# A decoder layer's self-attention with fp32r operands in four row quadrants, host-laid inputs, and each step's matmuls in groups

## The edit

The inputs are laid out on the host (transposes, padding and concatenation), so the transposes of x, the context and the experts' weights on TensorE, and the DRAM round trip of q and k, are gone. q and k are projected by weights that hold each head's 8 columns three times in a quadrant of 32 rows; ScalarE adds the bias and VectorE or GpSimd subtract a masked high part, so that a quadrant holds high and low fp32r parts of a head in 24 rows, two more bringing the maximum. There are 18 such projections ("jobs"): 3 are finished by VectorE, 15 by GpSimd, and ScalarE waits for all 15 before the first exponential. Maximum tiles now take their heads in turn, and a step with maximum tiles issues both tiles first, then the weighted sums of the step before, then all four scores. Steps 54 to 63 have no maximum tiles. `hid_hi` and `hid_lo` have three buffers in place of four, and the projection of the first half moves from step 56 to step 38.

```diff
-PARTS = 3
-PAIRS = PARTS * D
-MROW = PARTS * PAIRS
+ROWS = 32
+QK_ROWS = 3 * D
+M_AT = QK_ROWS
+SC_ROWS = QK_ROWS + 2
+VW = D + 1
+OW = 32
-PROJ = (56, 9)
+PROJ = (38, 9)
@@ maximum tiles
 def max_tile_of(t):
     u, i = divmod(t, UT)
     half, g = divmod(u, NG)
-    return u, GH * g + i // HB, HB * half + i % HB
+    return half, g, i % GH, i // GH
+def score_head(n, i):
+    lead = max_tile_of(min(UT + LEAD + 2 * n, MAX_TILES - 1))[2]
+    return (lead + 1 + i) % GH
@@ gpsimd
+            for s, (kind, g, half) in enumerate(PROJECTED[FAST:]):
+                src = stage[:, s % STAGE, :]
+                pool.wait_ge(staged, s + 1)
...
+                    link(G.tensor_scalar(pool_high[:, :], src, mask(kind), None, ALU.mult))
+                    last = G.tensor_tensor(stack_slice(kind, g, half), src, pool_high[:, :].bitcast(f32), ALU.subtract)
+                last.then_inc(pool_made, 1)
@@ scalar
+            sc.wait_ge(pool_made, JOBS - FAST)
             for n in range(STEPS):
                 for hh in range(GH):
-                    i = CTX_CHUNKS + GH * n + hh
+                    i = GH * n + hh
                     sc.wait_ge(score_ready, i + 1)
...
-                    nc.scalar.activation(probs[:, n % 2, hh, :], score_bank(i), ACT.Exp, scale=SCALE).then_inc(score_done, 1)
+                    A.activation(probs[:, n % 2, score_head(n, hh), :], score_bank(i), ACT.Exp, scale=SCALE).then_inc(score_done, 1)
@@ tensor
             def weighted_sums(n):
...
-                pe.wait_ge(score_done, CTX_CHUNKS + GH * (n + 1))
+                pe.wait_ge(score_done, GH * (n + 1))
                 for hh in range(GH):
-                    last = mm(pv_bank[VW * hh:VW * (hh + 1), :], v_strip[:, kb, GH * g + hh, :], probs[:, n % 2, hh, :],
+                    last = mm(pv_bank[OW * hh:OW * hh + VW, :], v_strip[:, kb, GH * g + hh, :], probs[:, n % 2, hh, :],
                               start=(kb == 0), stop=(kb == KB - 1))
...
-                tiles = iter(max_tiles_at(n))
-                for hh in range(GH):
-                    scores(n, hh)
-                    if hh == 0 and kb == KB - 2 and u + 1 < UNITS:
-                        max_rows(u + 1)
-                    if hh == 2 and n:
-                        weighted_sums(n - 1)
-                    if hh < 2:
-                        for t in tiles:
-                            max_tile(t)
-                            break
+                if kb == KB - 2 and u + 1 < UNITS:
+                    max_rows(u + 1)
+                tiles = list(max_tiles_at(n))
+                if tiles:
+                    for t in tiles:
+                        stacks_ready(t)
+                        slot = vec_slot("max", t)
+                        max_half(slot, t, 0)
+                        max_half(slot, t, 1).then_inc(vec_ready, 1)
+                    if n:
+                        weighted_sums(n - 1)
+                    for i in range(GH):
+                        scores(n, i, None)
+                else:
+                    for i in range(GH):
+                        scores(n, i, None)
+                        if i == 1:
+                            weighted_sums(n - 1)
```

More of the change, by code:

```diff
@@ L45 @@
 MAX_STEPS = STEPS - UT // 2
+K_PART, Q_PART, V_PART = range(3)
+PROJECTED = ([(K_PART, 0, 0), (Q_PART, 0, 0), (K_PART, 0, 1),
+              (K_PART, 1, 0), (K_PART, 1, 1), (Q_PART, 1, 0), (V_PART, 0, 0), (V_PART, 0, 1)]
+             + [(kind, g, h) for g in (2, 3) for kind, h in ((K_PART, 0), (K_PART, 1), (Q_PART, 0))]
+             + [(Q_PART, g, 1) for g in range(NG)])
+FAST = 3
+JOBS = len(PROJECTED)
+STAGE = 9
+BEFORE_MAX = 2
 FB = F // P
 FR = F - FB * P
[L49 to L54, removed]
 XJ = FB + 1
 XA = 2 * XJ
-WARM_UP = 6
+CTX_LOADS = 5
+PER = FB // CTX_LOADS
+CTX_CHUNKS = -(-FB // 4)
 NEWTON = 3
 LAG = 4
-WT_CHUNKS = NE + NE // 2
-PROJ = (56, 9)
+FOUR_FROM = GH * MAX_STEPS
+SCORE_TILES = GH * STEPS
+PROJ = (38, 9)
 ACC = XJ + LAG
-WT_FIRST, WT_EVERY = 14, 5
+WT_FIRST = 16
 def max_tiles_at(n):
@@ L77, in max_tile_of, with vec_jobs, stacks_for, build @@
     half, g = divmod(u, NG)
-    return u, GH * g + i // HB, HB * half + i % HB
[L81 to L99, removed]
+    return half, g, i % GH, i // GH
+def vec_jobs():
+    for t in range(UT + LEAD):
+        if t == UT:
+            yield "max rows", 0
+        yield "max", t
+    for n in range(STEPS):
+        u, kb = divmod(n, KB)
+        if kb == 2 and u:
+            yield "attended", u - 1
+        if n == PROJ[0]:
+            yield "attended T", 0
+        if n == PROJ[0] + 1:
+            yield "projected", 0
+        if n == PROJ[0] + 6:
+            yield "x1", 0
+        if kb == KB - 2 and u + 1 < UNITS:
+            yield "max rows", u + 1
+        for t in max_tiles_at(n):
+            yield "max", t
+    yield "attended", UNITS - 1
+    yield "attended T", 1
+    yield "projected", 1
+    yield "x1", 1
+    for th in range(2):
+        yield "crossed", th
+        yield "x2", th
+        yield "logits", th
+VEC_AT = {job: n for n, job in enumerate(vec_jobs())}
+def score_head(n, i):
+    lead = max_tile_of(min(UT + LEAD + 2 * n, MAX_TILES - 1))[2]
+    return (lead + 1 + i) % GH
+def stacks_for(u):
+    half, g = divmod(u, NG)
+    kinds = [(Q_PART, g, half), (K_PART, g, 0), (K_PART, g, 1)]
+    return max(PROJECTED.index(k) for k in kinds) + 1 - FAST
+def build(nc, x_T_in, x_in, early, rest, late, ctx_T_in, ctx_in, ctx_rest_in, w13_in, w2_in, out):
     f32 = mybir.dt.float32
     f32r = mybir.dt.float32r
-    bf16 = mybir.dt.bfloat16
-    u32 = mybir.dt.uint32
     i32 = mybir.dt.int32
@@ L115, in sem, with over @@
             return stack.enter_context(nc.semaphore(name))
+        def over(name, shape, dt):
+            with ExitStack() as scope:
+                return sb(name, shape, dt, scope)
         ident = sb("ident", [P, P], f32)
@@ L126, in build @@
         norm_s = sb("norm_s", [P, 4, HB], f32)
[L127 to L130, removed]
+        acc_T = sb("acc_T", [P, HALF], f32)
+        x1a_hi = sb("x1a_hi", [P, HALF], f32r)
+        x1a_lo = sb("x1a_lo", [P, HALF], f32r)
+        ctx_hi = sb("ctx_hi", [P, FB + 1, C], f32r)
+        ctx_rows = over("ctx_rows", [P, FB, C], f32)
         ctx_lo = sb("ctx_lo", [P, FB, C], f32r)
+        ctx_rest = over("ctx_rest", [FR, C], f32)
@@ L132, in build @@
         rest_lo = sb("rest_lo", [FR, C], f32r)
         ctx_T_hi = sb("ctx_T_hi", [P, F], f32r)
-        unsplit = ExitStack()
-        ctx_T = sb("ctx_T", [P, F], f32, unsplit)
-        unsplit.close()
+        ctx_T = over("ctx_T", [P, F], f32)
         ctx_T_lo = sb("ctx_T_lo", [P, F], f32r)
[L138 to L142, removed]
@@ L143, in build @@
-        first.close()
-        x2_T = sb("x2_T", [P, 2, HALF], f32)
+        begin = ExitStack()
+        stage = sb("stage", [P, STAGE, HALF], f32, begin)
+        begin.close()
+        moe = ExitStack()
+        silu = sb("silu", [P, 3, HALF], f32, moe)
+        act = sb("act", [P, 4, HALF], f32, moe)
+        moe.close()
+        gelu = sb("gelu", [P, 2, HALF], f32)
+        hid = sb("hid", [P, 3, HALF], f32)
+        hid_hi = sb("hid_hi", [P, 3, HALF], f32r)
+        hid_lo = sb("hid_lo", [P, 3, HALF], f32r)
@@ L245, in build @@
         pre_bias = sem("pre_bias")
[L246 to L253, removed]
+        job_ready = sem("job_ready")
+        fast_split = sem("fast_split")
+        fast_made = sem("fast_made")
+        staged = sem("staged")
+        pool_made = sem("pool_made")
         vec_ready = sem("vec_ready")
@@ L296, in _ @@
         def _(sp):
[L298 to L312, removed]
@@ new lines, in _ @@
+            pool.wait_ge(x_here, 16)
+            pool.wait_ge(late_here, 16)
+            G.tensor_tensor(pre_norm[:, :, :], x_rows[:, :, :],
+                            bias_p.unsqueeze(1).broadcast_to([P, TB, C]), ALU.add).then_inc(pre_bias, 1)
+            for tri, n in ((lt4, 4), (lt8, NE)):
+                link(G.memset(tri[:, :, :], 1.0))
+                G.affine_select(out=tri[:, :, :], in_=tri[:, :, :], compare_op=ALU.is_ge, fill=0.0, base=-1,
+                                pattern=[[1, n], [-1, n]], channel_multiplier=0).then_inc(masks_made, 1)
@@ new lines, in _ @@
+            for c in range(CTX_CHUNKS):
+                a, b = 4 * P * c, min(4 * P * (c + 1), F)
+                pool.wait_ge(ctx_T_here[min(b - 1, FB * P - 1) // (PER * P)], 16)
+                pool.wait_ge(ctx_T_here[min(a, FB * P - 1) // (PER * P)], 16)
+                link(G.tensor_copy(ctx_T_hi[:, a:b], ctx_T[:, a:b]))
+                G.tensor_tensor(ctx_T_lo[:, a:b], ctx_T[:, a:b], ctx_T_hi[:, a:b].bitcast(f32), ALU.subtract).then_inc(ctx_split, 1)
+            for c in range(CTX_CHUNKS):
+                a, b = 4 * c, min(4 * (c + 1), FB)
+                pool.wait_ge(ctx_here[(b - 1) // PER], 16)
+                pool.wait_ge(ctx_here[a // PER], 16)
+                link(G.tensor_copy(ctx_hi[:, a:b, :], ctx_rows[:, a:b, :]))
```

(176 more changed lines are left out.)

546 lines of the change are left out of this document (192 added, 354 removed).

## The computation

```python
N, C, H, D, F = 1024, 128, 16, 8, 6404
q, k, v = split(x @ qkv_w + qkv_b)                   # 16 heads of 8
a = softmax(q @ k.T * D ** -0.5) @ v                 # per head, 1024 x 1024
x = layernorm(x + a @ proj_w + proj_b)
h = gelu(x @ ctx.T) * (x @ ctx.T)                    # 1024 x 6404
x = layernorm(x + h @ ctx)
p = grouped_top2(softmax(x @ gate_w.T))              # 8 experts, 4 groups
x = layernorm(x + sum_e p[e] * ((silu(gate_e(x)) * up_e(x)) @ w2[e].T))
```

## Where the time went without the edit

| | |
|---|---|
| time, median of 3 runs | 535.74 us (533.64 to 924.61) |
| profiled execution, span | 532.6 us |
| TensorE busy | 446.6 us (84%) |
| VectorE busy | 374.1 us (70%) |
| ScalarE busy | 301.4 us (57%) |
| GpSimd busy | 133.8 us (25%) |
| chain that ended last | PE 66%, DVE 16%, issue 10%, DMA 5%, ACT 2% |

### One profiled run, no edit

The page is one execution under the profiler, slowest core; times in us unless marked ns, Lnnn a source line. Parts: engine busy times, 40 slices in busy tenths (PEclk is TensorE's granted clock), DMA queues, the critical chain, the costliest instruction groups (busy, mean ns, idle before and its releaser), DMA issues.

```text
span 532.6 us, 6690 instructions
## 1 busy us (share of the span) xinstructions
PE 446.6 (84%) x2331; PEld 260.1 (49%) x2331; DVE 374.1 (70%) x652; ACT 301.4 (57%) x543; POOL 133.8 (25%) x121
## 2 busy tenths in 40 slices
PE   6408100599999999999999989999999899999993
PEld 4303000122232323233234867887877776888883
DVE  3509300788888888888743989777897984868756
ACT  1502000177777777777799758887778676242220
POOL 9526200300000009100001954444433443000000
PEclk8858755599999999999999999999999999999998
DMA  4471221000000000000002300200000000000000
GB/s 158 114 197 62 91 78 81 12 1 2 1 1 2 1 1 2 1 1 2 2 2 61 98 0 2 79 1 1 1 1 1 1 0 2 1 0 2 1 20 20
DMA packets 9297, 14.67 MB, mean 28 GB/s; under 512 B 2501, under 2 KB 6857, under 8 KB 8977
## 3 DMA queue, kind: packets, MB, share of 16 engines
q1 hardware_dynamic: 9265, 14.26, 8.7%
HBM read 12.07 MB, written 2.10 MB: 27 GB/s over the span
## 4 chain that ended last, share of the span: by engine, by line
PE 66%; DVE 16%; issue 10%; DMA 5%; ACT 2%; SPq 1%; POOL 0%; DVEq 0%; ACTq 0%; POOLq 0%
PE psum L654 11%; PE psum L643 10%; PE psum L614 9%; DVE neg_max L918 6%; PE psum L833 5%; PE psum L733 3%; PE psum L734 3%; PE psum L746 3%; PE psum L735 3%; PE psum L747 3%; PE psum L748 3%; PE psum L818 3%; DMA q_stack<-kept_q 3%; PE psum L820 3%; PE psum L819 3%
## 5 line engine op out<-in xcount | busy, mean ns | idle before, releaser
L918 DVE TENSOR_REDUCE neg_max<-psum 128x1 f32<-128x1024 f32 x128 | 150.0, 1217 | 34.8 <-PE psum L614 34.1
L496 ACT ACTIVATE probs<-psum 128x512 f32<-128x512 f32 x256 | 138.4, 599 | 49.4 <-PE psum L643 48.2
L614 PE MATMUL psum<-k_stack,q_stack 128*128 128x512 bf16 x256 | 79.9, 397 | 24.5 <-DMA q_stack<-kept_q 17.1
L1120 DVE TENSOR_TENSOR hid<-gelu,psum 128x512 f32<-128x512 f32 (+1 forms) x102 | 69.1, 685 | 27.1 <-ACT gelu L522 22.7
L446 POOL TENSOR_TENSOR hid_lo<-hid,hid_hi 128x512 fp32r<-128x512 f32 (+1 forms) x51 | 66.5, 1304 | 82.5 <-ACT hid_hi L506 82.1
L643 PE MATMUL psum<-q_stack,k_stack 128*128 128x512 bf16 x256 | 86.4, 383 | 0.3 <-ACT probs L496 0.3
L506 ACT CAST hid_hi<-hid 128x512 fp32r<-128x512 f32 (+1 forms) x102 | 62.9, 616 | 18.8 <-DVE hid L1120 17.6
L522 ACT ACTIVATE gelu<-psum 128x512 f32<-128x512 f32 (+1 forms) x102 | 61.1, 599 | 16.8 <-PE psum L735 16.1
L654 PE MATMUL psum<-probs,v_strip 128*32 128x512 f32 x512 | 68.2, 605 | 0.2
L643 PEld LDWEIGHTS psum<-q_stack,k_stack 128*128 128x128 bf16 x256 | 20.8, 98 | 69.5 <-ACT probs L496 53.5
L614 PEld LDWEIGHTS psum<-k_stack,q_stack 128*128 128x128 bf16 x256 | 22.5, 99 | 59.4 <-DMA q_stack<-kept_q 17.3
(11 more groups left out here) (147 smaller groups left out, 642.4 us busy)
## 6 DMA issues: line engine op xcount, KB each, us to landing
ctx_rows<-in_ctx SPq DMA_DIRECT2D x5, 640.0 KB, 15.8
k_stack<-kept_k SPq DMA_DIRECT2D x1, 1728.0 KB
q_stack<-kept_q SPq DMA_DIRECT2D x3, 384.0 KB
w_rows<-in_L_ffn_w_weight SPq DMA_DIRECT2D x1, 1024.0 KB, 5.6
q_stack<-kept_q SPq DMA_DIRECT2D x3, 288.0 KB
kept_k<-k_parts SPq DMA_DIRECT2D x3, 256.0 KB, 2.9
kept_q<-q_parts SPq DMA_DIRECT2D x6, 128.0 KB, 5.8
k_stack<-kept_k SPq DMA_DIRECT2D x1, 576.0 KB
```

What stands on the lines that cost most here:

```text
L496: nc.scalar.activation(probs[:, n % 2, hh, :], score_bank(i), ACT.Exp, scale=SCALE).then_inc(score_done, 1)
L614: last = mm(slot[:, HALF * n:HALF * (n + 1)], q_stack[:, half, h, P * b:P * (b + 1)], k_stack[:, h, HALF * n:HALF * (n + 1)], start=True, ...
L918: V.tensor_reduce(neg_max[:, u, i:i + 1], slot, axis=AX.X, op=ALU.max, negate=True).then_inc(vec_free, 1)
L1120: V.tensor_tensor(hid[0:rows, k % 3, :], gelu[0:rows, k % 2, :], cross_bank(k)[0:rows, :], ALU.mult).then_inc(xa_hid, 1)
```

## Forecast, written ahead of the run

It took GpSimd's 15 jobs to bound the start and a loop of exponentials, sums and first score to bound the steps: 532.6 - 59 + 45 - 9 = 510 us span, about 513 as a time, range 494 to 556.

## Timing with the edit

Run time went up by 16.9%.

The changed kernel takes 625.48 us (median of 4 runs, 625.01 to 626.14) against 535.45 us for the kernel before (median of 4), a ratio of 1.169 (95% interval 1.166 to 1.171): 17% slower. The profiled execution has a span of 623.5 us. (One of the runs of before took 924.61 us; it is left out of the ratio.)

What follows compares the result with a forecast made beforehand.

Steps and rivals of the forecast that it cites:

- the step of 3.65 us: Attention steps with maxima: four exponentials 2.06, wait 0.15, sums 0.99, first score to its exponential 0.43; 54 steps make 197 us.
- the rival: Attention steps: TensorE's waiting lowers its clock to 1.2 GHz, a step takes 5.0 us, time about 587 us; slower given 0.20.
- the 2.2 of the sum: The ten attention steps without maxima: 2.2 us each, 22 us together, within the 228 us for the steps.
- The loop: Attention steps: sums wait for all four exponentials of the step before, scores stand behind them, nothing overlaps; 3.65 us a step.
- The start: Before the first exponential: DRAM round trip and transposes go, GpSimd's 15 jobs end near 43 us; gain about 59 us.
- The stages behind the steps: Cross stage after attention: twelve groups of four weight transposes go, 0.60 us each, with some switching 9 us gained; experts stay.

## Afterwards

### Why the prediction was wrong

The main cause of the measured outcome is TensorE's granted clock. With scores and maxima confined to a quadrant's 24 or 26 rows, it stays at 1.2 GHz through all 64 steps; when the same kernel contracts them over 128 rows and nothing else is changed but the exponentials' scale, it is back at 2.4 GHz in the second step and the kernel takes 535.5 us in place of 625.5. That is 90 us, the whole of the loss against before. The second cause is the grouped order, which costs 43 us in the kernel before at full clock (578.5 against 535.4) and 54 us in the changed one at half clock (625.5 against 571.1). The shorter start gives back 51. So even at 2.4 GHz the change is no gain, and the forecast of 513 us would have been 22 us too low: some 8 in the start, 10 in the steps and 5 behind them.

**The failed step: the step of 3.65 us, summed from durations at 2.4 GHz.** The sum had no term for the clock. The prediction took the sums (0.99) and the first score (0.43) from rows of before and forecast 513 us. Those durations hold only at the clock that they were taken at. In the changed kernel they are 1.83 and 0.83, a step is 4.78 us, and the 64 steps take 327.5 us where 228 were forecast.

**The reason given for the rival was wrong too.** The prediction did name a fall to 1.2 GHz as its way to the slow side (587 us), but put it down to TensorE waiting in every step, and gave slower only 0.20. Its 587 us is the forecast with 54 steps of 5.0 us, so it slowed only the steps with maxima; the ten without took 3.8 to 4.3 us, not the 2.2 of the sum. The runs speak against the reason: with the order of before put back, TensorE was busy for 65.00 of 65 us and the clock stayed 0.50; the kernel before with the grouped order waits in each step and keeps 1.00, and so does the changed kernel with 128 rows (TensorE busy for 59 of 65 us). The Trainium skill, in "TensorE: Matmul & The Clock Gate", section "What's actually happening", says that the gate goes by how busy TensorE has recently been. By that sentence the first of these would run at 2.4 GHz. The trace does not agree, and the measurement decides: being busy on record is not enough here; what counts as well is that the scores and maxima use all 128 rows and not a quadrant's, or what goes with that (see below).

**The loop was right.** The order makes exponentials and sums take turns. Forecast at full clock: 3.65 us a step (its terms add up to 3.63); measured with 128 rows: 3.63, and 3.55 in the kernel before with this order. VectorE's two maxima (2.36) hide in it, as said. 64 steps were forecast at 228 us; with the clock restored they took 238.3 (53.9 to 292.2). Of these 10 us, 4.6 are the ten steps without maxima at 2.66 and not 2.2, and 2.1 the first step, 5.74 us long (53.87 to 59.61) and at 1.2 GHz.

**The start was 8 us too good.** Forecast: 59 us gained; measured: 51.1. What ends last is indeed GpSimd's row of 15 jobs, but its multiply was priced by a cast of 0.65 us. The timeline of after shows what it takes:

```profile
11.39 1.56 POOL L378 TENSOR_SCALAR pool_high<-stage,early_w 128x512 fp32r<-128x512 f32 x1 [9.59 <-ACT stage L453]
13.04 1.27 POOL L379 TENSOR_TENSOR k_stack<-stage,pool_high 128x512 fp32r<-128x512 f32 x1
```

The next multiply starts at 14.41, so a job is 3.0 us, not 2.1; thirteen of them are 12 us more. The other two of the 15 make v and are one addition each, 2.61 us together and so 1.6 less than priced. The last job ends at 53.2, when the first exponential starts, in place of 43.

**The stages behind the steps gave 3 us, not 9.** From the last exponential to the end it is 242.8 us against 246.0. The twelve groups of four weight transposes are gone, but each was priced at its record of 0.60 us, with some switching. Matmul records overlap, and in the chain of the kernel before such a group stands with less:

```profile
370.60 0.44 PE psum L761 x4
```

By that, twelve are 5.3 us. Against it, the changed kernel is still at 1.2 GHz for the first 3.0 us of this stretch; at 2.4 GHz, with 128 rows, the stretch is 241.5 us. In all TensorE is busy in it for 227.7 us in place of 231.9 and idle for 15.1 in place of 14.1. ScalarE now also waits 9.1 us for sums before its copy to `hid_hi`, which fits three buffers in place of four, but TensorE's idle time grew by 1.0 only.

**What stays open.** More rows also means that the heads' matmuls no longer run side by side, so the experiment does not part "few rows" from "overlapping". It also set every exponential to 1, so the sums saw other values; the kernel before has 1.00 with its own values, but no run parts the two. How much full-row work is enough was not found: added full-array matmuls left the grouped order at 0.50 and moved the order of before back and forth between the two levels. The order of before together with 128 rows was not run in the changed kernel.

### What to carry to other kernels

Before summing a changed stage from rows of the old one, ask at which granted clock they were taken and whether the new matmuls fill the array as much: packing small contractions into row quadrants lets them run side by side, and here it came with half the clock, for everything else that runs between them too (1.83 us for the sums in place of 0.99). Read the program order on both engines as a loop: if the consumer's last output is needed before the producer's next input is made, the two durations add; one piece of the next group ahead of the wait opens it. And price an operation by a row of the same operation, not by its nearest relative.

### What the runs showed of the hardware

Matmuls in different row quadrants do overlap. In the steps of after that have no maximum tiles, four scores of 512 columns in four quadrants end within the time of one (timeline of after):

```profile
360.42 0.80 PE L600 MATMUL psum<-q_stack,k_stack 26*128 26x512 f32 x4
```

Here four take 0.80 us, and a single one of the same shape took 0.79 in the steps with maxima, both at 1.2 GHz. Two of 24 rows in one quadrant, the halves of a maximum tile, took 1.22 (grouped order with added work), so the second adds 0.43; by estimate four in one quadrant would take 2.08 us, and the quadrants make it 2.6 times as fast. The Trainium skill has 3.07 times for four row tiles in "TensorE: Matmul & The Clock Gate", section "Measured speedup vs the span model"; the records here agree that they overlap, with ends that are modelled. Full-array matmuls between two tiles take this away: the two tiles took 1.22 us together, and 1.22 each with added 128-row matmuls in front of each.

The four sums of 9 columns take as long as those of 32 columns: 1.05 us for the four heads (two records for each float32 matmul) in the kernel before with narrow sums, against 1.06 with wide ones, both at 2.4 GHz. And with the order of before put back in the changed kernel the granted clock was 0.51 on average from 60 to 320 us, while TensorE was on record as busy for 251 of these 260 us.
